# Other places in a static schedule: loop turns, transposes, the steps of a split and of a finish

**Profile.** The page is one execution under the profiler, slowest core; times in us unless marked ns, Lnnn a source line. Parts: engine busy times, 40 slices in busy tenths (PEclk is TensorE's granted clock), DMA queues, the critical chain, the costliest instruction groups (busy, mean ns, idle before and its releaser), DMA issues.

```text
span 4933.6 us, 70260 instructions
## 1 busy us (share of the span) xinstructions
PE 4135.6 (84%) x17522; PEld 1484.2 (30%) x17522; DVE 3823.1 (77%) x4863; ACT 3729.7 (76%) x6655; POOL 2382.7 (48%) x3621
## 2 busy tenths in 40 slices
PE   3798788888888888888888888888888888888887
PEld 1233222332233233223323322322332232233234
DVE  7895487878878887887888788788878878888733
ACT  1221398888888888888888888888888888888841
POOL 6300005436544743654564374456437445643764
PEclk9898799999999999999999999999999999999988
DMA  5324323112121211222112121211312121121135
GB/s 208 137 119 174 94 48 64 35 27 44 26 46 27 36 37 25 48 52 43 30 31 39 27 46 27 39 35 28 70 27 46 27 36 37 24 46 27 21 146 200
DMA packets 128905, 283.43 MB, mean 57 GB/s; under 512 B 31089, under 2 KB 37745, under 8 KB 121713
## 3 DMA queue, kind: packets, MB, share of 16 engines
q1 hardware_dynamic: 128624, 280.95, 23.8%
HBM read 189.76 MB, written 91.10 MB: 57 GB/s over the span
## 4 chain that ended last, share of the span: by engine, by line
PE 31%; issue 21%; ACT 13%; DVE 12%; POOL 9%; ACTq 1%; DMA 1%; DVEq 1%; POOLq 0%; SPq 0%
PE bank L1506 7%; PE pv_ps L1538 7%; ACT max_ps L1223 7%; PE max_ps L1553 5%; ACT prob L1213 5%; PE s_ps L1524 5%; DVE neg_max L1293 4%; PE bank L1488 3%; POOL z L1116 3%; POOL z L1064 2%; DVE att L1331 2%; POOL tmp L1064 2%; PE bank L1480 1%; PE bank L1457 1%; POOL hid L1064 1%
## 5 line engine op out<-in xcount | busy, mean ns | idle before, releaser
L1293 DVE TENSOR_REDUCE neg_max<-max_ps 128x1 f32<-128x1024 f32 x1536 | 1866.3, 1218 | 467.2 <-PE max_ps L1553 452.3
L1213 ACT ACTIVATE prob<-s_ps 128x512 f32<-128x512 f32 x3072 | 1764.5, 623 | 466.4 <-PE s_ps L1524 457.1
L1223 ACT ACTIVATE max_ps<-max_ps,neg_max 128x1024 f32<-128x1024 f32 x1536 | 1710.0, 1113 | 123.6 <-DVE neg_max L1293 121.4
L1524 PE MATMUL s_ps<-q_st,k_st 99*128 99x512 bf16 x3072 | 1175.4, 392 | 88.0 <-ACT prob L1213 61.9
L1553 PE MATMUL max_ps<-k_st,q_st 96*128 96x512 bf16 x3072 | 952.9, 392 | 324.3 <-ACT max_ps L1223 299.9
L1538 PE MATMUL pv_ps<-prob,v_t 128*32 128x512 f32 x6144 | 851.7, 628 | 1.0 <-ACT prob L1213 1.0
L1116 POOL TENSOR_TENSOR z<-tmp 128x256 f32<-128x256 f32 x144 | 100.8, 728 | 1429.1 <-DVE tmp L1391 1427.2
L1524 PEld LDWEIGHTS s_ps<-q_st,k_st 99*128 99x128 bf16 x3072 | 298.9, 97 | 1137.1 <-ACT prob L1213 864.6
L1064 POOL TENSOR_TENSOR tmp<-hid 128x512 f32<-128x512 f32 (+1 forms) x288 | 336.6, 1225 | 599.1 <-ACT hid L1198 584.7
L1331 DVE SCALAR_TENSOR_TENSOR att<-v,w_pe,att 128x496 f32<-128x496 f32 (+3 forms) x768 | 588.7, 767 | 0.1
L1506 PE MATMUL bank<-z,w_fc 128*128 128x256 f32 (+3 forms) x2304 | 516.7, 359 | 46.5 <-DVE v L1359 24.7
(11 more groups left out here) (131 smaller groups left out, 3845.5 us busy)
## 6 DMA issues: line engine op xcount, KB each, us to landing
parts_scratch<-parts SPq DMA_DIRECT2D x48, 768.0 KB, 4.3
q_st<-parts_scratch SPq DMA_DIRECT2D x288, 128.0 KB, 6.8
k_st<-parts_scratch SPq DMA_DIRECT2D x288, 128.0 KB, 7.3
xa<-in_x SPq DMA_DIRECT2D x32, 1024.0 KB, 7.6
norm<-inv_scratch SPq DMA_DIRECT2D x384, 64.0 KB, 2.0
x_scratch<-xa SPq DMA_DIRECT2D x16, 1024.0 KB, 4.1
x<-x_scratch SPq DMA_DIRECT2D x12, 1024.0 KB, 5.6
fc_freq_scratch<-fc_f SPq DMA_DIRECT2D x3, 3072.0 KB, 9.8
```

Source lines behind the costliest of these rows:

```text
L1213: nc.scalar.activation(prob[c % 2][:, h, :], s_ps[i % 2][:], ACT.Exp).then_inc(prob_ready, 1)
L1223: nc.scalar.activation(max_ps[unit % 2][:], max_ps[unit % 2][:], ACT.Exp, bias=neg_max[:, odd, unit:unit + 1], accum_out=row_sum[:, odd, u ...
L1293: nc.vector.tensor_reduce(neg_max[:, odd, unit:unit + 1], max_ps[unit % 2][:], op=ALU.max, axis=AX.X, negate=True).then_inc(max_ready, 1)
L1524: nc.tensor.matmul(s_ps[i % 2][:], k_st[u][0:KS, h, P * m:P * m + P], q_st[u][0:KS, h, HALF * hf:HALF * hf + HALF], start=True, stop=True) ...
```

**Timings so far.**

| what | value |
|---|---|
| time, median of 3 | 4941.92 us (4934.11 to 4947.36) |
| the profiled execution: its own time / its span | 4935.37 us / 4933.6 us |
| granted TensorE clock, mean | 0.956 |
| busy share PE / DVE / ACT / POOL | 84% / 77% / 76% / 48% |
| exponentials of the scores, each | 623 ns |
| exponentials for the sums, each, and the read of the accumulator | 1113 ns, 230 ns |
| maximum over 128x1024 | 1218 ns |
| split: remainder (reads the bank) / third part (reads SBUF) | 691 ns / 1039 ns |
| a pair of images, 2502.2 to 2675.6 us: idle time of ACT ahead of exponentials / ahead of sums | 19.1 us / 5.6 us |

**Computes.**

```python
def attention(x, qkv_w, proj_w, pe_w):
    qkv = conv1x1(x, qkv_w).reshape(b, NUM_HEADS, 2 * KEY_DIM + HEAD_DIM, n)
    q, k, v = jnp.split(qkv, [KEY_DIM, 2 * KEY_DIM], axis=2)
    attn = jax.nn.softmax(jnp.einsum('bhdn,bhdm->bhnm', q, k) * SCALE, axis=-1)
    out = jnp.einsum('bhdj,bhij->bhdi', v, attn).reshape(b, c, h, w)
    out = out + dwconv3x3(v.reshape(b, c, h, w), pe_w)
    return conv1x1(out, proj_w)
...
for i in range(N_BLOCKS):
    bf = bf + attention(bf, qkv_w[i], proj_w[i], pe_w[i])
    bf = bf + fmffn(bf, fc1_w[i], fc1_b[i], cw[i], fc2_w[i], fc2_b[i])
```

**Modification.**

- `ACT_TURN` goes from 31 to 30, `DVE_TURN` from 52 to 51.
- In even images both transposes of v stand at place 51 (before: 52 and 54).
- In even images the query-key projections stand at places 1 and 11 (before: 0 and 5), the output projections at 7 and 9 (before: 10 and 12).
- The last two steps of a split stood together two places behind the first two. Now each has a place of its own: 4 and 6, 14 and 16 in even images; 5 and 7, 13 and 15 in odd ones.
- In even images the remainder is written to `bank` itself instead of the SBUF tile `rest`, and `bank` is held until the last step of the split.
- The product and the sum of `finish` stood together at place 1; the sum (`add_finished`) is now at place 3.

```diff
--- before.py
+++ after.py
@@ -683,9 +683,9 @@
 LEAVE_EARLY = 2
 UNITS = HEADS * NT // 2
 SUM_LAG = 2
-SPLIT_LAG = 2
+QK_SECOND_AT = [[(4, 14), (6, 16)], [(5, 13), (7, 15)]]
 UNIT_LEAD = 8
-ACT_TURN, DVE_TURN = 31, 52
+ACT_TURN, DVE_TURN = 30, 51
 
 
 def unit_at(place):
@@ -698,15 +698,15 @@
 
 
 CONV_AT = [[14 + 2 * t for t in range(9)], [1 + 2 * t for t in range(9)]]
-DONE_AT = 1
+DONE_AT, ADD_AT = 1, 3
 SPLIT_AT, INVERT_AT = 23, 25
 
-QK_AT = [[(0, 0), (1, 1)], [(0, 3), (2, 3)]]
-PROJ_AT = [[(2, 2), (3, 0)], [(1, 3), (2, 1)]]
+QK_AT = [[(0, 1), (2, 3)], [(0, 3), (2, 3)]]
+PROJ_AT = [[(1, 3), (2, 1)], [(1, 3), (2, 1)]]
 ROWS_AT, INV_AT = [(6, 1), (14, 1)], [(6, 3), (14, 3)]
 
 V_AT = [[(12, 2), (12, 2)], [(12, 2), (13, 2)]]
-V_T_AT = [[(13, 0), (13, 2)], [(15, 0), (15, 2)]]
+V_T_AT = [[(12, 3), (12, 3)], [(15, 0), (15, 2)]]
 
 
 FC1_AT = [[(7, 1), (7, 2), (9, 0), (9, 2), (11, 3), (12, 0)],
@@ -1248,12 +1248,13 @@
             dve.wait_ge(consts_in, 16)
             nc.vector.tensor_copy(ident16[:], ident[:]).then_inc(const_ready, 1)
 
-            def split(j, n, second):
+            def split(j, n, s, op):
 
 
                 k, at = j + 2, slice(HALF * n, HALF * n + HALF)
                 step = 8 * k + 4 * n
-                if not second:
+                left = rest if s else bank
+                if op == 0:
                     if n == 0:
 
                         wait_from(dve, parts_out, 16 * k)
@@ -1267,22 +1268,27 @@
                     nc.vector.tensor_scalar(parts[:, 0, at], bank[:], ROOT_SCALE, None,
                                             ALU.mult).then_inc(split_step, 1)
                     dve.wait_ge(split_step, step + 1)
-                    nc.vector.scalar_tensor_tensor(rest[:], bank[:], ROOT_SCALE, parts[:, 0, at], ALU.mult,
+                    nc.vector.scalar_tensor_tensor(left[:], bank[:], ROOT_SCALE, parts[:, 0, at], ALU.mult,
                                                    ALU.subtract).then_inc(split_step, 1)
+                elif op == 1:
+                    dve.wait_ge(split_step, step + 2)
+                    nc.vector.tensor_copy(parts[:, 1, at], left[:]).then_inc(split_step, 1)
                 else:
-                    dve.wait_ge(split_step, step + 2)
-                    nc.vector.tensor_copy(parts[:, 1, at], rest[:]).then_inc(split_step, 1)
                     dve.wait_ge(split_step, step + 3)
-                    nc.vector.tensor_tensor(parts[:, 2, at], rest[:], parts[:, 1, at],
+                    nc.vector.tensor_tensor(parts[:, 2, at], left[:], parts[:, 1, at],
                                             ALU.subtract).then_inc(split_step, 1)
 
             def finish(j, hf):
 
                 at, half = slice(HALF * hf, HALF * hf + HALF), 2 * j + hf
-                flat = att[:].rearrange("p a b -> p (a b)")
                 dve.wait_ge(pv_done, NT * (half + 1))
                 dve.wait_ge(norm_in[hf], 16 * HEADS * (j + 1))
                 nc.vector.tensor_tensor(norm[:, at], pv_ps[:], norm[:, at], ALU.mult).then_inc(norm_step, 1)
+
+            def add_finished(j, hf):
+
+                at, half = slice(HALF * hf, HALF * hf + HALF), 2 * j + hf
+                flat = att[:].rearrange("p a b -> p (a b)")
                 dve.wait_ge(norm_step, 2 * half + 1)
 
                 dve.wait_ge(conv_taps, 9 * half + 9)
@@ -1335,7 +1341,7 @@
                 c = count(kind, n, j, q)
                 at = slice(HALF * (n % 2), HALF * (n % 2) + HALF)
                 if kind == "qk":
-                    split(j, n, False)
+                    split(j, n, s, 0)
                     return
                 if kind == "v" and n == 0:
 
@@ -1409,12 +1415,14 @@
                                 invert_sums(2 * j + 1 + hf, 1 - hf)
                         if m == 0 and h == DONE_AT and (attn if hf else post):
                             finish(j, 0) if hf else finish(j - 1, 1)
+                        if m == 0 and h == ADD_AT and (attn if hf else post):
+                            add_finished(j, 0) if hf else add_finished(j - 1, 1)
                         for kind, n, piece in jobs[c, h]:
                             if kind != "fc2" or piece == len(FC2_AT[n]) - 1:
                                 read_out(kind, n, j, q, s)
-                        before = divmod(HEADS * c + h - SPLIT_LAG, HEADS)
-                        if early and before in QK_AT[s]:
-                            split(j, QK_AT[s].index(before), True)
+                        for op, places in enumerate(QK_SECOND_AT[s]):
+                            if early and HEADS * c + h in places:
+                                split(j, places.index(HEADS * c + h), s, op + 1)
                         if attn and place in CONV_AT[hf]:
                             conv(j, hf, CONV_AT[hf].index(place))
 
@@ -1434,18 +1442,20 @@
             pe.wait_ge(const_ready, 1)
             last_job, last_s = [None], [None]
 
-            def bank_free(j, q):
+            def bank_free(j, q, s):
 
                 if last_job[0] is not None:
                     kind, n, dj, dq = last_job[0]
                     if kind == "qk":
-                        pe.wait_ge(split_step, 8 * (j - dj + 2) + (4 * n + 2))
+
+                        held = 2 if (s - dj) % 2 else 4
+                        pe.wait_ge(split_step, 8 * (j - dj + 2) + (4 * n + held))
                     else:
                         pe.wait_ge(used[kind], count(kind, n, j - dj, q - dq) + 1)
 
             def job(kind, n, piece, j, q, s):
                 if piece == 0:
-                    bank_free(j, q)
+                    bank_free(j, q, s)
                 at = slice(HALF * (n % 2), HALF * (n % 2) + HALF)
                 k = j + 1
                 image = lambda i: state[:, i % N_IMG, at] if isinstance(i, int) else \
```

**Forecast.** ScalarE, VectorE and TensorE together set the pace; waits reaching ScalarE's exponentials count. Terms: 2.3 us x 21 + 2.3 us x 23 = about 101 us, less 30% leaves 72 us: 4870 us, range 4820 to 4920.

**Outcome.** New time over old: 0.9775, so faster.

| what | before | after |
|---|---|---|
| time, median | 4940.51 us (4934.11 to 4947.36, 4 runs) | 4829.24 us (4825.01 to 4834.77, 4 runs) |
| ratio, 95% interval | | 0.9775 [0.9758, 0.9792] |
| span of the profiled execution | 4933.6 us | 4825.6 us |
| granted TensorE clock, mean | 0.956 | 0.967 |

The account below looks back on a forecast made before the run.

Parts of the forecast that it names:

- VectorE's loop turn: Ahead of place 52's maximum; one place earlier it falls into a 5.76 us wait for the bank: 1.5 us a pair.
- ScalarE's turn: Shows 1.01 us before place 31; 1.67 us of waiting one place earlier can hide it: 0.8 us a pair.
- Transposes beside Gelu: Both beside Gelu, the second no longer between scores of places 53 and 55, where ScalarE lost 1.39 us: 0.8 us.
- The fear that the scores of place 52 would come late: With both transposes beside Gelu, the scores of place 52 now come later; no separate size given.
- Spreading the split, the finish and the projections: Even steps and a remainder outside SBUF relieve crowded places: 1.0 us at the even image's start, 0.5 us in the odd.
- The rival: the held bank: Bank held until place 6 stalls TensorE; with crowding at 14 and 16, 2.5 us twice a pair: about 5000 us; slower 0.05.
- The 30% taken off: Part of the summed gain returns as waits for TensorE, busy in most of the pair: about 101 us becomes 72 us.

**Why the prediction was right in its direction and range, and wrong in its parts.**

A place is one of the 64 steps of an image, with one exponential of ScalarE; a pair is the two images (even and odd) of one loop iteration. A turn is the end of an iteration on one engine. The bank is the one in PSUM that most matmuls share.

Forecast were 4870 us, with 4820 to 4920 as the range; measured were 4829.24 us, ratio 0.9775 [0.9758, 0.9792]. The gain was 111 us. The terms added up to 101 us, and 30% was taken off (that leaves 71 us, not the 72 written; nothing hangs on it). That the sum came so near is in part luck: one term was much too small, one gave nothing, and one was right by itself but gave nothing on top of the others.

- **Main cause: VectorE's loop turn.** At the end of each loop iteration VectorE issued nothing for 2.8 us. This turn was moved from ahead of a maximum that ScalarE waits for to ahead of a read-out that waits 5.76 us for TensorE anyway. Moved alone, it took the kernel from 4938.93 to 4857.65 us: 81 us, where all edits together gave 111. The prediction named the place and the mechanism rightly. The term was mis-sized: 1.5 us a turn forecast, 81 us / 21 turns = 3.9 us measured. At the turn itself 2.4 us were won, as the end of the odd image shows (17.52 us, then 15.15). Another 1.8 us was won between places 4 and 16 of the following even image, which took 17.54 us and then 15.70, and which the prediction had at nothing. Of that, 1.0 us goes with TensorE's granted clock: before, it fell to 1.2 GHz between places 12 and 16 in 13 of 21 pairs (6.53 us, against 4.92 in the other 8), and with the turn moved in none. The other 0.8 us goes with GpSimd's work, which now lies 2.7 us later against the places, beside other VectorE steps (a cast of 1.16 us took 0.72). Both links are inferred from the trace; no run changed either alone.
- **ScalarE's turn.** The step that failed: a wait of 1.67 us one place earlier was to hide a turn of which 1.01 us could be seen. Moved alone it gave 4935.95 against 4938.93 us, ratio 0.999 [0.998, 1.0], where 17 us were counted. The whole turn takes 2.5 us on average (2.35 to 2.64 in the kernel before). There 1.45 us of it lay hidden under ScalarE's own exponential and running sum. Ahead of place 30 only the rest of one short exponential hides any of it, and the wait grew from 1.67 to 2.44 us in the pair shown, 0.8 us beyond the scores. The visible part of a turn was taken for the whole.
- **Transposes beside Gelu.** Right in direction, and mis-sized: 0.8 us a pair forecast, 1.8 measured from place 50 to the end of the even image with this edit alone (16.71 us, then 14.89), and 39 us in the kernel's time. The prediction took a wait of 1.39 us ahead of place 54 to be made by the second set of transposes. The clock was in it too: TensorE had been at 1.2 GHz just before, and that stretch had some of the lower clock in all 21 pairs. With the transposes at place 51 it had some in 6 of 21, and pairs without it took 14.38 us. The fear that the scores of place 52 would come late did not come true: they were ready 0.56 us before ScalarE came to them.
- **Spreading the split, the finish and the projections.** 1.5 us a pair were forecast, 1.0 of them in the even image. Alone this gave 28 us, near what the term says (1.5 x 23 = 35). But on top of the turns and transposes it gave nothing: without it the kernel took 4822.44 us (ratio 0.9762 [0.9746, 0.9779]), with it 4829.24 (0.9775 [0.9758, 0.9792]). The step that failed is the plain addition of the terms. What stood in the way is the held bank, which the same edit brought. With the bank freed after the second step of the split the kernel took 4793.93 us, so that the spreading then gave 28 us on top of the turns and transposes.
- **The rival: the held bank.** Holding the bank until the last step of the split does make TensorE wait, as this rival said: 2.39 us ahead of the output projection, once a pair, with 2.13 us lost by ScalarE. At the stop or just behind it the clock fell in 12 of 21 pairs, and places 4 to 16 took 17.85 us in them, against 15.44 in the others. Freeing the bank early made the kernel 35 us faster than the kernel after. The rival gave the stop and the crowding 2.5 us twice a pair and no gain from the turns; the stop came once, and the turns more than paid for it.
- **The 30% taken off** stood for waits for TensorE that would come back. Three things took from the sum: the held bank, the turn of ScalarE, and TensorE's lower clock behind a standstill. VectorE's turn and the transposes gave more than their terms, so the sum as a whole needed no deduction. No term had the clock in it, though the time at 1.2 GHz fell from 9.6 to 4.1 us a pair and the mean granted clock rose from 0.956 to 0.967.

**What to carry to other kernels.**

The end of a hardware loop's iteration has a price of its own for each engine. Look for a start that is late though both its input and its engine were ready, and put the turn ahead of the longest wait of that engine, one at least as long as the whole turn and not only as its visible part.

Free a PSUM bank that many jobs share at the first step that can copy its content away. Here the few tenths of a microsecond saved by reading from it again were lost when the next job stood two microseconds at it.

Gains in a static schedule did not simply add up here: four parts gave 151 us one by one and 111 together. An edit moved what it did not touch. It moved an engine off the chain (here GpSimd) against the others, and it changed where TensorE stood idle and so in how many iterations its clock was low. When a stretch without an edit changes, compare iterations with and without the lower clock before looking for another cause.

**What the runs showed of the hardware.**

- A turn of the loop took 2.84 us on VectorE (2.72 to 2.95) and 2.49 us on ScalarE (2.35 to 2.64) in the kernel before, over 20 turns, from the end of the branch at line 878 to the next operation of the engine's sequencer. The chain at the turn of VectorE:

```profile
2658.32 0.06 DVEq L878
2658.38 2.93 issue
2661.31 0.10 DVEq L878
```

- The branch instruction itself took 63 ns on VectorE and 45 ns on ScalarE (medians). The Trainium skill, "Advanced Engine Details and Errata", section "Control Flow Timing", gives about 108 ns for a compare-and-branch. The instruction took less than that here, and the whole turn of these long loop bodies over twenty times as much; the measurement decides for both.
- In every one of these 40 turns one packet of the queue that loads instructions (8 KB) started 0.9 to 1.2 us behind the branch, and the engine issued again 1.5 to 2.0 us after the packet's start. That the turn waits for this load is inferred.
- The branch is issued while the engine still runs what came before it, and the turn overlaps that. ScalarE's turn left 1.01 us of idle time where an exponential and a running sum were still to run, and 2.44 us where only one exponential was.
- TensorE's granted clock fell to 1.2 GHz at a few places of the pair, during or behind stretches in which TensorE stood idle. Of the idle time between places 8 and 12 there were 2.17 us in the 13 pairs of the kernel before in which it then fell, and 1.41 us with VectorE's turn moved, where it fell in none of 21. Idle time alone does not tell: with the transposes moved, 2.6 to 2.7 us stood between places 48 and 51 in all pairs, and the clock fell in 6 of 21. Eight matmuls on v took 1.74 us where the clock was at 1.2 GHz nearly throughout, and 1.06 us at 2.4 GHz.
- VectorE's steps on 128x512 that read PSUM took 0.67 to 0.70 us whatever GpSimd did. The third part of the split with both inputs in SBUF took from 0.69 to 1.55 us in the kernel before, median 1.10; with one of them in PSUM it took 0.68 us in the kernel after. The Trainium skill, "SBUF — State Buffer", section "Who interferes with whom", says that a VectorE instruction with two SBUF inputs contends with a GpSimd instruction that reads SBUF, and one with at most one outside certain modes does not. These durations agree.
- The cast from SBUF took 0.42 to 1.35 us in the kernel before (median 0.62), the cast from PSUM 0.68 us in the kernel after. With the steps spread, the second and third parts of an even image's two splits took 2.70 us from the bank and 3.16 us from SBUF. So holding the bank saved VectorE 0.46 us a pair, and the kernel was 35 us slower for it.
